# Moving the normalisation of the narrow attentions from VectorE to GpSimd

## The diff under test

For the narrow attentions, the two subtract-and-multiply instructions of a pair (128x128 each) are issued by GpSimd, in the first quarter, behind the reciprocal root and the addition of the output bias to the middle pair, ahead of the subtraction of chunk 0. On VectorE the maxima of chunk 2 stand right behind their bias, and those of chunk 3 ahead of the back pair's division. On TensorE the value projection of the front pair stands ahead of the weighting of chunk 2 of the back pair. The scores tile is reserved from one step earlier on. The other parts (cross0, moe, columns) keep normalising on VectorE.

```diff
--- before.py
+++ after.py
@@ -132,11 +132,11 @@
         pool.tensor_tensor(self.rstd[:, slot, :], self.var_eps[:, slot, :], self.minus_half[:, :],
                            ALU.pow).then_inc(self.rstd_ready, 1)
 
-    def normalise(self, dve, slot, xn):
-
-        dve.wait_ge(self.rstd_ready, slot + 1)
+    def normalise(self, eng, slot, xn):
+
+        eng.wait_ge(self.rstd_ready, slot + 1)
         for u in range(2):
-            last = dve.tensor_scalar(xn[:, u, :], self.x[:, 2 * (slot % PAIRS) + u, :], self.moments[:, slot, u, 0:1],
+            last = eng.tensor_scalar(xn[:, u, :], self.x[:, 2 * (slot % PAIRS) + u, :], self.moments[:, slot, u, 0:1],
                                      self.rstd[:, slot, u:u + 1], ALU.subtract, ALU.mult)
         return last
 
@@ -194,7 +194,7 @@
         self.xnT = sb("xnT", [C, 2, 2 * TOK], span=front)
         self.row_max = sb("row_max", [TOK, 4, 8])
 
-        self.scores = sb("scores", [TOK, 4, 8, TOK])
+        self.scores = sb("scores", [TOK, 4, 8, TOK], span=(4 * phase, last))
         self.probsT = sb("probsT", [TOK, 2, 8 * TOK])
         self.inv_sum = sb("inv_sum", [TOK, 2, HEADS])
         self.sumsT = sb("sumsT", [128, 2, 2 * TOK])
@@ -341,6 +341,13 @@
         sync.dma_start(self.buf.ctxT[:, p % 2, :, :],
                        self.context[2 * p:2 * p + 2].rearrange("u c k -> c u k")).then_inc(self.ctx_loaded[p % 2], 16)
 
+    def normalise(self, pool, p):
+        n = self.base + p
+        if p == 0:
+            wait_all(pool, self.guards.get("tiles", ()))
+        wait_for(pool, self.s.xnT_psum, n - 1)
+        self.core.normalise(pool, self.phase * PAIRS + p, self.buf.xn[:, p % 2, :, :]).then_inc(self.s.xn_ready, 1)
+
     def subtract_max(self, pool, p, chunk):
         c = (self.base + p) * 4 + chunk
         wait_for(pool, self.s.max_ready, c + 1)
@@ -528,13 +535,6 @@
         act.copy(self.buf.heads_outT[:, :, :].rearrange("p u t -> p (u t)"), self.bank_front[:, 0:256]).then_inc(self.s.headsT_ready, 1)
 
 
-
-    def normalise(self, dve, p):
-        n = self.base + p
-        if p == 0:
-            wait_all(dve, self.guards.get("tiles", ()))
-        wait_for(dve, self.s.xnT_psum, n - 1)
-        self.core.normalise(dve, self.phase * PAIRS + p, self.buf.xn[:, p % 2, :, :]).then_inc(self.s.xn_ready, 1)
 
     def add_bias_to_scores(self, dve, p, chunk):
         c = (self.base + p) * 4 + chunk
@@ -601,6 +601,8 @@
         if r == 0:
             if middle:
                 middle.add_bias(pool, middle_pair)
+            if upcoming:
+                upcoming.normalise(pool, upcoming_pair)
             if middle:
                 middle.subtract_max(pool, middle_pair, 0)
         if r == 1:
@@ -651,11 +653,11 @@
             if back:
                 back.transpose_probs(pe, back_pair, 3)
                 yield True
+            if front:
+                front.project_v(pe, front_pair)
+                yield True
             if back:
                 back.weigh_values(pe, back_pair, 2)
-                yield True
-            if front:
-                front.project_v(pe, front_pair)
                 yield True
         if r == 2:
             if lean:
@@ -781,9 +783,6 @@
             if middle and not lean:
                 middle.add_bias_to_scores(dve, middle_pair, 2)
                 yield True
-            if upcoming:
-                upcoming.normalise(dve, upcoming_pair)
-                yield True
             if middle and not lean:
                 middle.find_max(dve, middle_pair, 2)
                 yield True
@@ -796,11 +795,11 @@
             if middle and not lean:
                 middle.add_bias_to_scores(dve, middle_pair, 3)
                 yield True
+            if middle and not lean:
+                middle.find_max(dve, middle_pair, 3)
+                yield True
             if back:
                 back.divide_by_sums(dve, back_pair, 1)
-                yield True
-            if middle and not lean:
-                middle.find_max(dve, middle_pair, 3)
                 yield True
         if r == 3:
             if lean:
```

## The program it belongs to

```python
def _layernorm(x, axis=-1, eps=1e-05):
    m = jnp.mean(x, axis=axis, keepdims=True)
    v = jnp.var(x, axis=axis, keepdims=True)
    return (x - m) / jnp.sqrt(v + eps)
...
x = x + _L0_attn_ref(_layernorm(x), ...)    # 16 heads of 8, causal           (self0, narrow)
x = x + _L0_xattn_ref(_layernorm(x), ctx)   # 16 heads of 64, 77 keys         (cross0, wide)
x = x + _L0_ffn_ref(_layernorm(x), ...)     # top-2 mixture of 8 experts      (moe)
x = x + _L1_attn_ref(_layernorm(x), ...)    # 16 heads of 8, relative bias    (self1, narrow)
x = x + _L1_xattn_ref(_layernorm(x), ctx)   # 16 heads of 8, 77 keys, mask    (cross1, narrow)
x = x + _L1_ffn_ref(_layernorm(x), ...)     # gated columns                   (columns)
```

## The kernel as it stood

| | before |
|---|---|
| time, median of 3 runs | 443.52 us (442.55 to 443.59) |
| profiled execution | 440.83 us, span 439.0 us on the slowest core |
| busy PE / DVE / ACT / POOL | 379.3 / 314.5 / 228.4 / 198.1 us (86 / 72 / 52 / 45%) |
| chain that ended last | PE 60%, DVE 17%, issue 9%, ACT 7%, POOL 4% |
| L348 POOL, narrow_b subtraction, x32 | 49.7 us, 1562 ns each |
| L560 DVE, narrow_b maxima, x32 | 31.2 us, 993 ns each |
| spans of the cores | 435.1 to 439.0 us |

### Its profile

One profiled execution on the slowest core, in us unless ns is written; L12 is line 12 of the kernel. 1 busy time (PEld: TensorE's weight loads), 2 busy tenths in 40 slices (PEclk: granted clock), 3 DMA queues, 4 the chain that ended last, 5 costly groups with the idle time before them and its releaser, 6 DMA issues.

```text
span 439.0 us, 8834 instructions; the slowest of 8 cores (435.1 to 439.0 us)
## 1 busy us (share of the span) xinstructions
PE 379.3 (86%) x3329; PEld 305.2 (70%) x3329; DVE 314.5 (72%) x744; ACT 228.4 (52%) x379; POOL 198.1 (45%) x242
## 2 busy tenths in 40 slices
PE   2869877989999998979999997967988999997784
PEld 1445565669798986869999997834655777664464
DVE  2589936767886887783667774598999889652885
ACT  3359752553544655362222233256888988774431
POOL 3176793332312545330144423275676656641442
PEclk9999987998999999998999999996999999966998
DMA  6600000000170000030048730000000000000001
GB/s 96 210 0 2 2 0 1 1 8 1 51 247 1 0 2 2 1 64 1 1 93 96 88 98 0 1 1 1 9 7 10 9 2 1 1 2 0 1 12 39
DMA packets 13206, 12.83 MB, mean 29 GB/s; under 512 B 4219, under 2 KB 11563, under 8 KB 12780
## 3 DMA queue, kind: packets, MB, share of 16 engines
q1 hardware_dynamic: 13164, 12.26, 13.3%
HBM read 9.64 MB, written 2.62 MB: 28 GB/s over the span
## 4 chain that ended last, share of the span: by engine, by line
PE 60%; DVE 17%; issue 9%; ACT 7%; POOL 4%; DMA 2%; SPq 1%; POOLq 0%; DVEq 0%; ACTq 0%
PE banks L425 7%; PE banks L1361 6%; PE banks L414 4%; PE banks L441 4%; PE banks L1346 3%; PE banks L1347 3%; PE banks L1348 3%; PE banks L1039 3%; PE banks L1075 3%; PE banks L1050 3%; PE banks L1017 2%; PE banks L1064 2%; DVE narrow_b_row_max L560 2%; DVE narrow_b_scores L554 2%; PE banks L1770 2%
## 5 line engine op out<-in xcount | busy, mean ns | idle before, releaser
L348 POOL TENSOR_TENSOR narrow_b_scores<-narrow_b_scores,narrow_b_row_max 128x1024 f32<-128x1024 f32 (+1 forms) x32 | 49.7, 1562 | 22.7 <-DVE narrow_b_row_max L560 22.7
L1406 ACT ACTIVATE moe_gate<-banks 128x512 f32<-128x512 f32 x32 | 19.1, 597 | 62.0 <-PE banks L1348 62.0
L965 POOL TENSOR_TENSOR cross_probs<-cross_exps,cross_inv_sums 128x616 f32<-128x616 f32 x16 | 19.5, 1219 | 62.9 <-DVE cross_inv_sums L1232 62.9
L425 PE MATMUL banks<-ident,narrow_b_scores 128*128 128x128 f32 (+1 forms) x256 | 37.3, 292 | 5.1 <-ACT narrow_b_scores L478 4.2
L1472 DVE TENSOR_TENSOR moe_hidden<-moe_gate,banks 128x512 f32<-128x512 f32 x32 | 22.0, 686 | 25.8 <-ACT moe_gate L1406 25.7
L425 PEld LDWEIGHTS banks<-ident,narrow_b_scores 128*128 128x128 f32 (+1 forms) x256 | 30.0, 152 | 14.7 <-ACT narrow_b_scores L478 8.2
L348 POOL TENSOR_TENSOR narrow_a_scores<-narrow_a_scores,narrow_a_row_max 128x1024 f32<-128x1024 f32 x16 | 30.7, 1930 | 20.6 <-DVE narrow_a_row_max L560 20.6
L484 ACT COPY narrow_b_probsT<-banks 128x1024 f32<-128x1024 f32 (+1 forms) x32 | 32.4, 1013 | 12.9 <-PE banks L425 12.6
L1361 PE MATMUL banks<-moe_wd,moe_hidden 128*128 128x128 f32 x256 | 34.3, 277 | 0.8 <-DVE moe_hidden L1472 0.5
L1361 PEld LDWEIGHTS banks<-moe_wd,moe_hidden 128*128 128x128 f32 x256 | 31.2, 191 | 1.6 <-issue 0.8
L478 ACT ACTIVATE narrow_b_scores<-narrow_b_scores 128x1024 f32<-128x1024 f32 (+1 forms) x32 | 28.7, 898 | 5.1 <-POOL narrow_b_scores L348 5.0
(11 more groups left out here) (278 smaller groups left out, 1135.7 us busy)
## 6 DMA issues: line engine op xcount, KB each, us to landing
bias_lines<-self_line SPq DMA_DIRECT2D x1, 2048.0 KB, 24.1
moe_gate_raw<-in_moe_gate SPq DMA_DIRECT2D x1, 1024.0 KB, 6.2
moe_up_raw<-in_moe_up SPq DMA_DIRECT2D x1, 1024.0 KB, 10.3
moe_wd<-in_moe_down SPq DMA_DIRECT2D x1, 1024.0 KB, 11.9
self_bias<-bias_lines SPq DMA_DIRECT2D x1, 1024.0 KB, 6.0
x_all<-in_x SPq DMA_DIRECT2D x4, 128.0 KB, 5.7
self_w<-in_self_w SPq DMA_DIRECT2D x2, 256.0 KB, 3.1
cross_w_raw<-in_cross_wq SPq DMA_DIRECT2D x1, 512.0 KB, 8.2
```

The source lines that it names most:

```text
L348: pool.tensor_tensor(scores, scores, self.buf.row_max[:, chunk, :].unsqueeze(2).to_broadcast([TOK, 8, self.KL]), ALU.subtract).then_inc(se ...
L425: last = pe.transpose(self.banks_probsT[0:self.KL, h * TOK:(h + 1) * TOK], self.buf.scores[:, chunk, h, 0:self.KL], self.core.ident[:, :])
L965: pool.tensor_tensor(self.probs[:, r % 2, :, :], self.exps[:, r % 2, :, :], self.inv_sums[:, r % 2, :].unsqueeze(2).to_broadcast([TOK, 8, ...
L1406: act.activation(self.gate[:, e % 2, :, :], self.bank_gate[e % 2].rearrange("p (f t) -> p f t", f=self.F_TILES), ACT.Silu).then_inc(self.g ...
```

## On the chip

Change in run time: +0.69%.

The changed kernel takes 445.94 us (median of 16 runs) against 443.16 us before: ratio 1.0069, 95% interval 1.005 to 1.0088. One of the 16 runs (460.00 us, cores of one die at a lower clock than the others) is left out of the ratio. It is slower by 0.7%, where 1.2% faster was forecast. The profiled execution took 447.93 us, its slowest core 446.1 us.

A forecast was written before the change was run, and what follows sets the result against it. VectorE was taken to set the pace of self-attention steps (12.93 of 13.07 us), afterwards TensorE's 11.57 us as floor. Seven steps x 0.7 = 4.9 us plus about 0.5 us in cross-attention: 443.5 - 5.4 = 438.1 us, range 433.5 to 442.0.

The forecast's parts named there:

- The other moves only keep VectorE and ScalarE supplied.: Rest of the diff beside the normalising move: claimed only to keep these two engines supplied, with no time of its own.
- For two 128x128 instructions I estimate 0.8 us.: GpSimd, ahead of its first subtraction: both normalising instructions together 0.8 us, judged from a 128x256 addition of 0.74 us.
- the whole 0.7 us that was to be won per step: Narrow self-attention steps: third subtraction, its exponential and the output projection come about 0.7 us sooner; seven steps, 4.9 us.
- The change takes these 2.03 us off VectorE: Self-attention step: VectorE loses 2.03 us of normalising, leaving 10.9 us; TensorE's 11.57 us become the floor, at most 1.5 us gained.
- the way through the third subtraction: Self-attention step: GpSimd's third subtraction can start at 324.1 instead of 324.81, so this way gains about 0.7 us.
- About 0.5 us: Masked cross-attention: TensorE is busy 12.79 of 13.00 us, so its steps gain only tenths, about 0.5 us in all.
- The way to the other side: GpSimd needs 1.5 us or more per normalising instruction, third subtraction 1.5 us later, 454 us; slower by over 0.3%: 0.06.

## Afterwards

### Why the prediction was wrong

The main cause of the slowdown is outside the work that was moved. One line of the diff reserves the scores tile one step earlier and so moves other tiles in SBUF. The 16 source rows of the bias lines (2 MB from which the bias of self1, the second self-attention, is made) land on a multiple of 1,024 bytes; their 2 MB transfer then holds TensorE's next program block back for some 3 us longer (18.6 to 19.6 us after the issue instead of 15.8 to 16.4), and TensorE stands still in the expert mixture for 1.5 to 2.4 us on every core. With that line alone added to the kernel before, the time rose to 445.11 us (ratio 1.004); with those rows, and five tiles behind them, moved by 448 bytes in the changed kernel, it fell to 442.35 us (0.9983 of before) and the stop was gone.

- **"The other moves only keep VectorE and ScalarE supplied."** This step failed, and it decided the sign. It put the rest of the diff at no cost, and with it the line that moves tiles in SBUF. The places of tiles were not priced at all, and they cost the stop of 1.5 to 2.4 us. The block had only 0.5 to 1.1 us to spare before, and nothing of that stands in the rows of an attention step. Two of these moves also cost TensorE time in the cross-attention (below).
- **"For two 128x128 instructions I estimate 0.8 us."** Mis-sized by half: one takes 0.79 us on GpSimd, two take 1.58. The estimate scaled a 128x256 addition of 0.74 us down by columns, but this other kind of instruction costs more for half the columns. It ate the whole 0.7 us that was to be won per step: the third subtraction starts 7.79 us after the statistics, before 7.78. With one of the two instructions left out, a self1 step fell from 12.99 to 12.20 us, so GpSimd's chain does set the step. This term alone leaves the forecast without its gain: with the stop gone the kernel took 442.35 us, 4.3 us more than the 438.1 us forecast.
- **"The change takes these 2.03 us off VectorE", and the way through the third subtraction decides.** Right in kind. VectorE's busy time in a step fell from 12.93 to 11.46 us, by 1.47 us and not by 2.03, and the step followed GpSimd's chain.
- **"About 0.5 us" gained in the cross-attention.** Its three stretches lost 0.7 us instead (32.51 to 33.19, and 33.20 with the rows moved). GpSimd's longer chain is not what costs there: with one normalising instruction left out they still took 33.15 us. The waits of TensorE stand at two of the other moves. The value projection, which now stands ahead of the weighting, waits 0.26 to 0.30 us for ScalarE in each of the three steps, where before no such wait stands. In the third step, which grew most (10.27 to 10.75 us), the maxima of chunk 3 now stand ahead of the division, and TensorE waits 1.13 us for the division instead of 0.68. That these waits make the 0.7 us is read from the traces; no run undid these moves alone. The third step on core 0, changed kernel:

```profile
372.42 0.66 PE L400 MATMUL banks<-cross_w,narrow_b_ctxT 128*77 128x128 f32 x4 [0.26 <-ACT narrow_b_k_wide L509]
...
376.47 0.44 PE L470 MATMUL banks<-ident,narrow_b_heads_out 128*128 128x128 f32 x2 [1.13 <-DVE narrow_b_heads_out L570]
```

and before:

```profile
369.33 0.66 PE L393 MATMUL banks<-cross_w,narrow_b_ctxT 128*77 128x128 f32 x4
...
372.61 0.44 PE L463 MATMUL banks<-ident,narrow_b_heads_out 128*128 128x128 f32 x2 [0.68 <-DVE narrow_b_heads_out L570]
```

- **The way to the other side** was named as a slow GpSimd chain, 454 us. GpSimd was slower than estimated, but only enough to cancel the gain; the loss came another way.

The parts add up as follows. Without the stop the changed kernel stands at 0.998 of before, with an interval that reaches 1.0001. The stop stretches the mixture from 19.45 to 22.50 us (means of eight cores), by 3.05 us, and 442.35 + 3.05 = 445.4 us as an estimate, against 445.94 measured. In the kernel before, the same places cost only 21.65 - 19.96 = 1.69 us: a mean stop of 1.42 us and 0.27 us around it. In the changed kernel the mean stop was 1.87 us, with the same 0.27 us 2.14. The other 0.9 us is the clock: behind the stop it fell to the 1.2 GHz level for a part on five of eight cores, and on none where only the places were changed. On those five the stretch took 22.73 to 23.70 us, on the three others 21.19 to 21.89 us. That the stop itself is 0.45 us longer in the changed kernel comes from the block, which landed on the mean 20.0 us after the issue instead of 19.5; TensorE came to the end of its block at the same time in both (19.2 to 19.3 us). Why the block landed later is not shown, and each kernel has one profiled execution.

In the same stretch the change also gains: where nothing stops TensorE, it takes 19.45 us instead of 19.96. Before, VectorE's normalising (0.60 us) stood ahead of a product of the mixture for which TensorE then waited 0.32 us; this wait is gone.

That TensorE's program comes by DMA agrees with the Trainium skill, page "Runtime: NRT & Kernel Launch", section "Instruction fetch mechanics": the sequencer fetches the next block of 16 KiB over a DMA queue of its own while it executes the current one. The trace agrees: packets of 16,384 bytes in a queue of kind instruction, and a stop that ends 1.30 to 1.53 us after one has landed.

Two things stay open. Why rows on a multiple of 1,024 bytes make the transfer quicker and the block later was not settled; the packets show both, not the order in which a DMA engine takes them. Only one place on such a multiple was run, and two places 448 bytes beyond one. And the seven stretches up to the third pair of cross0, the wide attention, took 90.4 us before and 91.5 to 92.6 in the runs of the changed work, but 91.4 also with the places alone. They move with the clock granted there. The last of the seven took 24.2 to 24.7 us on cores whose clock stayed at 1.00 in it and 25.7 to 29.7 us where a part of it ran at the 1.2 GHz level. It was 27.5 us or more on one of eight cores before, on two with the places alone, on six or seven in the runs of the changed work (three with one normalising instruction left out), so a cost of the change by way of the clock is not excluded; it would be part of the 442.35 us without the stop.

### What to carry to other kernels

Before moving work to another engine, take that instruction's own duration on that engine; a row of another kind scaled by columns was off by a factor of two here, which was the whole gain. A change of lifetimes is a change of places: look at what moves, and at large transfers that read from it. If TensorE stops in the middle of a matmul group with "issue" as the releaser, look for its program block in the DMA view, and for the transfer that is under way there.

### What the runs showed of the hardware

A 2 MB transfer on the way held TensorE's program block back by some 12 us (kernel before) to 15 us (changed): TensorE was at the place where the fetch is due 4.0 us after the issue, and the block came 16 or 19 us after it. In the kernel before this cost nothing, since the block still arrived 0.5 to 1.1 us ahead of need.

Moving the 16 source rows of that transfer by 448 bytes changed its duration from 22.2 to 23.9 us and the block's arrival from 19 to 16 us after the issue. The quicker transfer was the worse one.

A transfer out of 4 rows instead of 16 took 22.2 us for 0.5 MB, as long as 2 MB out of 16 rows, with a DMA share of 20.5% instead of 82.8%. The Trainium skill, page "DMA: Bandwidth & Descriptors", section "Why a DMA increments its semaphore by 16 and not by 1", says that the engines used are the largest number up to 16 that divides the slowest dimension of both sides; four here, and the trace agrees.

A subtract-and-multiply of 128x128 with two per-row scalars took 796 ns on GpSimd and 342 ns on VectorE (medians), and on VectorE up to 1,777 ns beside GpSimd's subtractions.
